# Three kinds of TensorE steps wait for the tile that holds their operand, not for every tile given so far

## What was changed

Of the steps behind the second attention, "turn x" waits for the tile of its own batch's last "turn" step, the first half of "project" for the "turn x" tile, and "logits" for the "turn h" tile. Before, each waited until every tile ahead of it was emptied. The wait for the buffer in `tile_at` stays, and so does the order of all steps.

```diff
                 tile = tile_at(s)
-                if name in ("turn x", "logits") or name == "project" and half == 0:
-                    pe.wait_ge(tile_done, s.tile)
+                if name == "turn x":
+                    pe.wait_ge(tile_done, turns_of[CHUNKS * (FIRST2 + GROUPS * (s.g + 1)) - 1] + 1)
+                if name == "project" and half == 0:
+                    pe.wait_ge(tile_done, tile_of("post", s.g, ("turn x", 0)) + 1)
+                if name == "logits":
+                    pe.wait_ge(tile_done, tile_of("post", s.g, ("turn h", 0)) + 1)
                 if name == "turn x" and s.g == 0:
                     pe.wait_ge(late_loaded, 64)
```

## The computation

```
x = x + ln(latent_attention(ln(x)))            # 16 heads, keys and values from a latent of 32
h = ln(x)                                      # input of the block
x1 = h + causal_attention(ln1(h)) @ Wproj      # 16 heads of 8
h2 = ln2(x1)
gates = softmax(h2 @ Wgate); mask = top 2 of 8 experts
pos = cumsum(mask) over all 4096 tokens        # place in the expert's queue, capacity 1024
x = x + ln(x1 + sum of gate * expert(h2))      # experts 128 -> 512 -> 128, gelu
```

## The kernel as it stood

| | before |
|---|---|
| median of 3 runs | 1778.24 us (1773.01 to 1778.27) |
| the profiled execution | 1778.63 us, its span 1776.9 us |
| mean granted TensorE clock | 0.915 |
| PE busy | 1536.4 us, 86% |
| DVE busy | 1167.9 us, 66% |
| ACT busy | 794.3 us, 45% |
| POOL busy | 357.2 us, 20% |
| HBM traffic over the span | 34 GB/s |

### One profiled run, no edit

The page is one execution under the profiler, slowest core; times in us unless marked ns, Lnnn a source line. Parts: engine busy times, 40 slices in busy tenths (PEclk is TensorE's granted clock), DMA queues, the critical chain, the costliest instruction groups (busy, mean ns, idle before and its releaser), DMA issues. The chain is left out here.

```text
span 1776.9 us, 27968 instructions
## 1 busy us (share of the span) xinstructions
PE 1536.4 (86%) x9809; PEld 889.4 (50%) x9809; DVE 1167.9 (66%) x3512; ACT 794.3 (45%) x1601; POOL 357.2 (20%) x469
## 2 busy tenths in 40 slices
PE   4889999999999999999999998999999898349920
PEld 3544555554554545555564555555555554338820
DVE  3675666768667666767568888786887773413326
ACT  1115454454535544455545664545456456013312
POOL 1001111012111211013221131132114114225532
PEclk9569999999999999999998998989899989569965
DMA  3311212012212031011010033010011000114441
GB/s 84 71 37 25 45 28 46 19 37 69 52 37 50 2 107 42 23 37 68 20 42 26 25 150 126 20 35 28 20 28 44 19 2 9 34 31 126 121 108 47
DMA packets 69413, 86.16 MB, mean 48 GB/s; under 512 B 12954, under 2 KB 54953, under 8 KB 68760
## 3 DMA queue, kind: packets, MB, share of 16 engines
q1 hardware_dynamic: 65176, 79.07, 16.9%
q0 software_dynamic: 4096, 5.30, 0.9%
HBM read 31.72 MB, written 29.43 MB: 34 GB/s over the span
## 5 line engine op out<-in xcount | busy, mean ns | idle before, releaser
L1475 DVE CUSTOM_DVE_ANT_0 tile_ps<-tile_ps,late_key 128x128 f32<-128x128 f32 (+7 forms) x1024 | 757.6, 780 | 275.6 <-PE tile_ps L1096 269.4
L923 ACT ACTIVATE probs<-score_ps 128x512 f32<-128x512 f32 (+2 forms) x1280 | 643.9, 557 | 557.1 <-PE score_ps L1118 546.5
L703 POOL TENSOR_SCALAR_AFFINE_SELECT probs<-probs 128x512 f32<-128x512 f32 x256 | 163.0, 638 | 1000.3 <-ACT probs L923 999.5
L1118 PE MATMUL score_ps<-stack,latent 98*128 98x512 f32 (+2 forms) x768 | 252.5, 393 | 12.8 <-ACT probs L923 8.1
L1096 PE MATMUL tile_ps<-stack,q_all 96*128 96x512 f32 (+2 forms) x768 | 238.0, 401 | 19.3 <-DVE max_of L1475 16.4
L1096 PE MATMUL tile_ps<-latent,stack 96*128 96x512 f32 (+2 forms) x768 | 230.9, 394 | 14.8 <-DVE max_of L1475 9.4
L1118 PE MATMUL score_ps<-q_all,stack 104*128 104x512 f32 (+2 forms) x768 | 222.8, 382 | 3.9 <-DMA q_all<-max_rows 3.0
L1096 PEld LDWEIGHTS tile_ps<-stack,q_all 96*128 96x128 f32 x768 | 133.1, 203 | 134.1 <-DVE max_of L1475 93.2
L1118 PEld LDWEIGHTS score_ps<-stack,latent 98*128 98x128 f32 x768 | 130.2, 189 | 117.2 <-issue 49.2
L1096 PEld LDWEIGHTS tile_ps<-latent,stack 96*128 96x128 f32 x768 | 126.4, 198 | 116.4 <-DVE max_of L1475 86.4
L1118 PEld LDWEIGHTS score_ps<-q_all,stack 104*128 104x128 f32 x768 | 133.0, 197 | 80.8 <-ACT probs L923 56.7
(11 more groups left out here) (164 smaller groups left out, 1212.8 us busy)
## 6 DMA issues: line engine op xcount, KB each, us to landing
stack<-q_high SPq DMA_DIRECT2D x128, 128.0 KB
stack<-q_low SPq DMA_DIRECT2D x64, 128.0 KB
q_all<-q_scratch SPq DMA_DIRECT2D x48, 128.0 KB
stack<-k_scratch SPq DMA_DIRECT2D x192, 32.0 KB
expert_in<-slots_in SPq DMA_DIRECT2D x8, 516.0 KB, 5.8
q_scratch<-products SPq DMA_DIRECT2D x8, 512.0 KB, 3.5
slots_in<-attended SPq DMA_DIRECT2D x2, 2048.0 KB, 8.7
token_out<-attended SPq DMA_DIRECT2D x2, 2048.0 KB, 18.2
```

The lines of the kernel that those rows point to most:

```text
L703: pool.affine_select(out=part, in_=part, compare_op=ALU.is_ge, fill=0.0, base=0, pattern=[[0, GROUP], [1, P]], channel_multiplier=-1).then ...
L923: act.activation(out, scores, ACT.Exp, scale=KDIM ** -0.5 if s.g < FIRST2 else HD2 ** -0.5).then_inc(probs_ready, 1)
L1118: last = pe.matmul(bank[:, at:at + BANK - start], keys_of(s.g, h + k, ROWS2, slice(P * kb, P * (kb + 1))), queries_of(s.g, h + k, ROWS2, s ...
L1475: ins = dve.tensor_tensor_reduce(row, row, late_key[:, SEQ - keys:], 1.0, MASKED, ALU.add, ALU.max, max_of[:, h, qb:qb + 1])
```

## On the chip

New time over old: 0.9900, so faster.

| | before | after |
|---|---|---|
| median | 1776.75 us (6 runs, 1773.01 to 1779.79) | 1761.45 us (6 runs, 1752.69 to 1765.93) |
| ratio | | 0.9900, 95% interval 0.9875 to 0.9925 |
| the profiled execution | 1778.63 us, span 1776.9 us | 1752.69 us, span 1751.0 us |
| its mean granted TensorE clock | 0.915 | 0.924 |
| its PE busy | 1536.4 us | 1521.1 us |

The change made the kernel 1.0% faster: 15.3 us between the medians, 17.8 us by the ratio, and at least 13.3 us by the end of its interval. The profiled execution of after is the fastest of its six, with the highest granted clock of them (0.924; the median of the six is 0.9175), so its trace shows more than a typical one.

A forecast was written before the change was run, and what follows sets the result against it. TensorE was taken to bound the kernel between about 1070 and 1400 us. Of 10.6 us of waits about 8 us were left after a quarter off, less about 1 us given back: 7 us off 1778.2, so 1771 us, range 1765 to 1778 us.

The forecast's parts named there:

- standing time in this stretch reaches the end: Between about 1070 and 1400 us TensorE is 8 or 9 tenths busy, so its standing there mostly reaches the end.
- the last batch gains nothing: In the last batch no max tile stands between the steps; old and new wait name the same tile, so nothing is gained.
- a quarter of the 10.6 us belongs to steps whose waits stay: Some waiting belongs to the second half of "project" or "turn h"; a quarter taken off leaves about 8 us.
- 1 us is given back at the next max tile or at the DMA of the row maxima: Once released, TensorE meets the next max tile's buffer or the row maxima by DMA sooner, giving back about 1 us.
- The clock: TensorE's clock, granted at 8 or 9 tenths in these slices, would be granted slightly less for a denser stream.
- the ceiling: Waits before "project" and "logits" (6.3 us) and before the transposes (4.3 us): 10.6 us in eight waits at most.
- the slower side: Lower clock, banks met at worse moments and new waits using up the gain: 1784 us; slower by over 0.3%, chance 0.06.
- a hundredth of the clock over 330 us: In the changed stretch, a hundredth less granted TensorE clock over the 330 us costs more than 3 us.

## Looking back

### Why the prediction was right in direction and too small

**The main cause.** Nine TensorE steps no longer stand for a max tile that they don't touch. In the trace before TensorE stood 10.6 us for that in eight waits; after, none of the eight is there. That is the larger part of the 15.3 us between the medians (1776.75 and 1761.45 us; 17.8 us by the ratio 0.9900). The rest goes with TensorE's clock: compared at the same mean granted clock, the executions of the two kernels differ by 12.4 us, and by 13.2 us when the change was timed once more.

**That standing time in this stretch reaches the end: right.** The predicted reason was that TensorE bounds the kernel there. Between the same two steps of the order, one ahead of the first loosened step and one behind the last that gained (441.6 us apart before), its idle time fell by 10.0 us, and this stretch shortened by that and by the faster matmuls.

**That the last batch gains nothing: right.** Its waits of 10.6, 5.2 and 2.8 us were there unchanged.

**That a quarter of the 10.6 us belongs to steps whose waits stay: wrong.** This was a guess without a row. All eight waits vanished; the term should have been 10.6 us and not 8.

**That 1 us is given back at the next max tile or at the DMA of the row maxima: open.** TensorE's waits for the max tiles were 16.4 us before and 16.5 us after, for the DMA 3.0 and 3.0 us. In a second trace of the kernel after they were 16.8 and 3.7 us, 1.1 us more than before.

**The clock had the wrong sign.** This is the step that failed. The prediction took 10.6 us as the ceiling, and let the clock speak for the slower side only: a denser stream would be granted slightly less. The traces show the opposite. Before, the clock fell from full to half speed at three of the eight waits, once after 8 us without a gap and 0.93 us of standing; time at half clock in the stretch was 68.2 us before and 41.0 and 47.8 us in two traces after, and the mean granted clock in it rose from 0.92 to 0.95 and 0.94. Of the 27.2 us that the first of them lacks, 17.0 us stood at these three waits and 10.2 us at no loosened step. With all old waits kept but TensorE's standing filled with 96 useless transposes, the three falls were gone, the stretch was 7.3 us shorter, and the median went from 1776.84 to 1773.69 us (ratio 0.9976, 0.9959 to 0.9994). VectorE's gap stayed in that kernel, so its earlier start isn't what did it. That the falls go with the gaps is shown at these places of single traces; the times bear it out weakly, as the kernel before, timed against itself, differed by 0.2%.

With 10.6 us for the waits and 4.3 us for the clock, as that kernel's ratio has it, the sum is 14.9 us. Measured were 15.3 us between the medians, and 15.1 us by the ratio when the change was timed once more (0.9915, 0.9901 to 0.9930, which leaves out the 0.9940 of the waits alone). The predicted 1771 us were 7 us off a median of 1778.2 us from three executions; the median of six is 1776.75 us, so 1.5 us of the miss lie there. The lower bound of the range, 1765 us, lay only 2.6 us below the supposed ceiling (1778.2 less 10.6 us is 1767.6 us), and that ceiling left the clock out. On the slower side, a hundredth of the clock over 330 us makes 1781.5 us by the prediction's own price; the other 2.5 us up to its 1784 us have no term.

The Trainium skill, "TensorE: Matmul & The Clock Gate", section "A second HAM failure mode: psum-queue depth-cycling", tells of short idle spells between groups of matmuls that make the clock swing between its two levels without any long wait. By that rule removed gaps can give back more than their own length. The three places where the fall went with the gap agree, and the five waits with no fall right behind them show that it doesn't hold for each gap. The same page, under "Terms", puts the penalty at the throttled time times the share of the clock that is lacking, which is half of it at half clock. Here it was 0.34 to 0.39 of it in four traces and 0.18 in a fifth, less than half.

**What stays open.** How much clock the change brings in a typical execution. The two halves of the change, timed apart, gained 1.6 us (the new wait for "turn x") and 8.0 us (those for "project" and "logits"), together 9.6 us and not 15. At equal clock they gained 4.7 and 5.1 us, close to the 4.3 and 6.3 us of standing that they remove: the executions of the first were granted 0.915 of the clock in the median against 0.918 of before, though it has three gaps less. The kernel before had 0.918 in one set of executions and 0.914 in another. A gap isn't the only trigger either: in one of the two traces of after the clock fell at the "logits" step with no gap in front of it, and two falls that both traces of after lack stood at no loosened step.

### What to carry to other kernels

A wait of TensorE on "everything so far" is to be replaced by a wait on the one result that is read, wherever the order interleaves a side chain with a main stream; read the ceiling from the waits in front of just those steps, and take all of it where TensorE bounds the stretch and the operand is long ready. Then look at the granted clock right behind each of these waits, in windows of 1 us: where it falls there, the wait may cost more than its length. To tell the clock's part from the wait's, fill the gap with work that nobody reads and keep the wait; and compare executions that were granted the same clock, because two sets of executions of one kernel can differ in it.

### What the hardware showed that I had not expected

- The clock fell to half after 0.9 to 1.5 us of standing, once directly behind 8 us of gapless work. Most such waits did not do this: of the eight, five had no fall right behind them (one began 2 us behind "logits" of batch 2, and it came in all seven traces, with the wait or without), among them "turn x" and "project" of batch 0 (1.45 and 1.28 us) and the longest, "project" of batch 2 (1.63 us).
- The falls can repeat. Two executions of the same kernel had the same nine falls in a stretch of 441 us, each 1 us earlier in the second, which began the stretch 1.1 us earlier. Both were granted nearly the same clock over the span; all executions of that kernel range from 0.909 to 0.927, and the time goes with it: the five at 0.913 took 1780.2 us in the median, the seven at 0.919 took 1773.6 us.
- With 96 transposes more the kernel was 0.24% faster (0.06 to 0.41%), hardly more than the 0.18% between two sets of runs of the kernel before.
- A microsecond at half clock cost 0.34 to 0.39 us of time in four traces. A possible reason is that part of the loss is time in which TensorE would have waited anyway; that is argued from the ratio and not measured.
